# MoE blocks: a group's expert weights packed into one transfer with five buffers, and the down product two groups behind gate and up

### Which function is being tuned?

```python
# 64 experts, top 6, hidden 256, inner I=176, at most CAP=32 tokens per expert, 2048 tokens; all float32
scores = softmax(x @ gate_w.T); topk_w, topk_i = top_k(scores, 6)
buf = zeros(E, CAP + 1, H).at[flat_i, slot].set(x[token_ids])   # rows of each expert
g = einsum('ech,ehi->eci', buf, w_gate)
u = einsum('ech,ehi->eci', buf, w_up)
y = einsum('eci,eih->ech', silu(g) * u, w_down)
out = (y[flat_i, slot] * (flat_w * valid)[:, None]).reshape(T, 6, H).sum(axis=1)
out = out + silu(x @ sw_gate) * (x @ sw_up) @ sw_down           # shared expert, inner 352
x = x + 0.5 * out
```

### Which lines change?

The gate, up and down weights of a group lie in one DRAM array with 17,408 bytes per partition (2176 KB per group), and one transfer brings them. The 176 inner rows of down are laid out as 128 rows for each of four experts, and the other 48 rows at partitions 0 to 47 for even experts and 64 to 111 for odd ones, two experts side by side, zeros between. The hidden rows have 240 columns in place of 176: VectorE writes the last 48 twice, times a 0/1 mask for even and for odd slots, so that the second transpose has 112 rows, and the second part of the down product contracts over 112 rows. There are five buffers in place of four; to make room, router buffers now share memory with others. The down product and the split run two groups behind gate and up. In the first MoE block the load of group 3 is issued ahead of the router's last small transfers.

```diff
-INNER_SPLIT = (96, 80)
+MAIN = 128
+TAIL = INNER - MAIN
+ODD_TAIL = 64
+TAIL_ROWS = ODD_TAIL + TAIL
+GROUP_ROW = EPG * CHUNKS * SHARED + EPG * DIM + EPG // 2 * DIM
-WBUFS = 4
+WBUFS = 5
...
         def load_group(e, g):
             b = g % WBUFS
             if g >= WBUFS:
                 e.wait_ge(s["y"], base["y"] + g - WBUFS + 1)
-            e.dma_start(gu_w[b], a["expert_in"][g]).then_inc(s_w[b], 16)
-            for k, rows in enumerate(INNER_SPLIT):
-                e.dma_start(dn_w[b][0:rows, k], a[f"expert_out{k}"][g]).then_inc(s_w[b], 16)
+            e.dma_start(group_w[b], a["expert_rows"][g]).then_inc(s_w[b], 16)
...
             e.dma_start(table[TOKENS:TOKENS + 1], zrow).then_inc(s["rows"], 16)
+            if first:
+                load_group(e, 3)
             e.wait_ge(s["half"], base["half"] + 1)
...
-            for g in range(3 if first else WBUFS, GROUPS):
+            for g in range(4 if first else WBUFS, GROUPS):
                 load_group(e, g)
...
             def gate_up(g):
-                e.wait_ge(s_w[g % WBUFS], base[f"wb{g % WBUFS}"] + 48 * (g // WBUFS + 1))
+                e.wait_ge(s_w[g % WBUFS], base[f"wb{g % WBUFS}"] + 16 * (g // WBUFS + 1))
...
             def down(g):
...
-                for k, rows in enumerate(INNER_SPLIT):
+                for k, rows in enumerate((MAIN, TAIL_ROWS)):
                     for j in range(EPG):
+                        w = dn_tail[g % WBUFS][0:rows, j // 2, :] if k else dn_w[g % WBUFS][:, j, :]
                         ins = nc.tensor.matmul(bank[6][CAP * j:CAP * (j + 1), 0:DIM],
-                                               hT[g % 2][0:rows, k, CAP * j:CAP * (j + 1)],
-                                               dn_w[g % WBUFS][0:rows, k, j, :], start=(k == 0), stop=(k == 1))
+                                               hT[g % 2][0:rows, k, CAP * j:CAP * (j + 1)], w, start=(k == 0), stop=(k == 1))
...
-            for g in range(GROUPS + 1):
+            for g in range(GROUPS + 2):
                 if g < GROUPS:
                     gate_up(g)
-                if g >= 1:
+                if 1 <= g <= GROUPS:
                     hidden_T(g - 1)
                 if g + 1 < GROUPS:
                     rows_T(g + 1)
-                if g >= 1:
-                    down(g - 1)
+                if g >= 2:
+                    down(g - 2)
...
-                    nc.vector.tensor_tensor(hh[g % 2], sg[g % 2], bank[2 + g % 2][:, INNER:SHARED], ALU.mult
-                                            ).then_inc(s["h"], 1)
-                if g >= 1:
-                    split(g - 1)
+                    nc.vector.tensor_tensor(hh[g % 2][:, 0:MAIN], sg[g % 2][:, 0:MAIN], bank[2 + g % 2][:, INNER:INNER + MAIN], ALU.mult)
+                    for odd in range(2):
+                        lo = MAIN + ODD_TAIL * odd
+                        ins = nc.vector.scalar_tensor_tensor(out=hh[g % 2][:, lo:lo + TAIL], in0=sg[g % 2][:, MAIN:INNER],
+                                                             scalar=parity[:, odd:odd + 1], in1=bank[2 + g % 2][:, INNER + MAIN:SHARED],
+                                                             op0=ALU.mult, op1=ALU.mult)
+                    ins.then_inc(s["h"], 1)
+                if g >= 2:
+                    split(g - 2)
```

More of the change, by code:

```diff
@@ L285, in moe @@
         s, base = shared_sems("moe", dict(
-            w=7 * 16, wsh=64, rows=32, halfin=16, tokrow=32, logit=4, shmm=12, mt=2, tokt=1, xgt=GROUPS, gu=GROUPS, ht=GROUPS,
+            w=8 * 16, wsh=64, rows=32, halfin=16, tokrow=32, logit=4, shmm=12, mt=2, tokt=1, xgt=GROUPS, gu=GROUPS, ht=GROUPS,
             y=GROUPS, lgsb=5, exp=1, shg=12, shu=12, bufT=GROUPS, sg=GROUPS, hTsb=GROUPS, expin=1,
@@ L289, in moe @@
             xrow=16, sdm=8, sdx=8, seen=1, seent=1, pairs=1, **{f"gat{i}": 16 * (hi - lo) for i, (lo, hi) in enumerate(GATHERS)},
-            **{f"wb{b}": 48 * GROUPS // WBUFS for b in range(WBUFS)}))
+            **{f"wb{b}": 16 * len(range(b, GROUPS, WBUFS)) for b in range(WBUFS)}))
         sl = sems(tag, "oneh mix done")
@@ L300, in moe @@
         c = Carve()
-        gu_w = [c(EPG * CHUNKS * SHARED).rearrange("p (e k i) -> p e k i", e=EPG, k=CHUNKS) for _ in range(WBUFS)]
-        dn_w = [c(EPG * 2 * DIM).rearrange("p (k e d) -> p k e d", e=EPG, k=2) for _ in range(WBUFS)]
+        group_w = [c(GROUP_ROW) for _ in range(WBUFS)]
+        main_at = EPG * CHUNKS * SHARED
+        tail_at = main_at + EPG * DIM
+        gu_w = [w[:, 0:main_at].rearrange("p (e k i) -> p e k i", e=EPG, k=CHUNKS) for w in group_w]
+        dn_w = [w[:, main_at:tail_at].rearrange("p (e d) -> p e d", e=EPG) for w in group_w]
+        dn_tail = [w[:, tail_at:GROUP_ROW].rearrange("p (e d) -> p e d", e=EPG // 2) for w in group_w]
         hsT = xn[:].rearrange("p t d -> p (t d)")[:, 0:6 * BLOCK].rearrange("p (b c n) -> p b c n", b=2, c=3)
@@ L314, in moe @@
         yp = c(3 * GROUPS * DIM // 2, BF16).rearrange("p (k g d) -> p k g d", k=3, g=GROUPS)
-        c.at = max(c.at, end)
+        yp_end, c.at = c.at, end
+        gate = c(2 * P).rearrange("p (k e) -> p k e", k=2)
+        v8 = c(TILES * 8).rearrange("p (t e) -> p t e", t=TILES)
+        r8 = c(TILES * 8).rearrange("p (t e) -> p t e", t=TILES)
+        top32 = c(64)
+        best = c(CAP)
+        bestB = c(64)
+        tok = c(CAP)
+        tokrow = c(P, parts=GROUPS)
+        assert c.at <= yp_end
+        c.at = yp_end
         top = c.at
@@ L320, in moe @@
         prob = c(TILES * EXPERTS).rearrange("p (t e) -> p t e", t=TILES)
+        iota_n = c(TOKENS // 2)
+        zrow = c(ROW, parts=1)
         assert c.at <= end
@@ L329, in moe @@
         sg = [c(INNER) for _ in range(2)]
-        hh = [c(INNER) for _ in range(2)]
+        hh = [c(MAIN + TAIL_ROWS) for _ in range(2)]
         hT = [c(DIM).rearrange("p (k n) -> p k n", k=2) for _ in range(2)]
         yres = [c(DIM) for _ in range(2)]
-        gate = c(2 * P).rearrange("p (k e) -> p k e", k=2)
         sh_w = c(CHUNKS * 2 * SHARED).rearrange("p (k g i) -> p k g i", k=CHUNKS, g=2)
         sh_d = c(3 * DIM).rearrange("p (c d) -> p c d", c=3)
-        v8 = c(TILES * 8).rearrange("p (t e) -> p t e", t=TILES)
-        r8 = c(TILES * 8).rearrange("p (t e) -> p t e", t=TILES)
         esum = c(TILES)
         einv = c(TILES)
[L340 to L344, removed]
         tokp = c(GROUPS)
@@ L354, in moe @@
         junk = c(EPG)
-        iota_n = c(TOKENS // 2)
         iota_bf = c(P // 2, BF16)
@@ L359, in moe @@
         jmask = c(EPG)
-        zrow = c(ROW, parts=1)
+        parity = c(2)
         def load_group(e, g):
@@ L380, in sync @@
             for dst, src in ((iota_n, "iota_row"), (iota_bf, "iota_bf"), (tile_off, "tile_off"),
-                             (key_off, "key_off"), (jmask, "slot_mask"), (thresh, "pair_starts")):
+                             (key_off, "key_off"), (jmask, "slot_mask"), (parity, "slot_parity"), (thresh, "pair_starts")):
                 e.dma_start(dst, a[src]).then_inc(s["w"], 16)
@@ L409, in pe @@
             ln_pe(e)
-            e.wait_ge(s["w"], base["w"] + 7 * 16)
+            e.wait_ge(s["w"], base["w"] + 8 * 16)
             e.wait_ge(s["lgsb"], base["lgsb"] + 1)
@@ L500, in hidden_T @@
                     e.wait_ge(s["hTsb"], base["hTsb"] + g)
-                for k, rows in enumerate(INNER_SPLIT):
-                    lo = k * INNER_SPLIT[0]
-                    ins = nc.tensor.transpose(bank[1][0:rows, k * P:(k + 1) * P], hh[g % 2][:, lo:lo + rows], ident[:])
+                for k, rows in enumerate((MAIN, TAIL_ROWS)):
+                    ins = nc.tensor.transpose(bank[1][0:rows, k * P:(k + 1) * P], hh[g % 2][:, k * MAIN:k * MAIN + rows], ident[:])
                 ins.then_inc(s["ht"], 1)
@@ L589, in act @@
                         e.wait_ge(s["y"], base["y"] + g - 2)
-                    hi = INNER_SPLIT[0]
-                    nc.scalar.copy(hT[(g - 1) % 2][0:hi], bank[1][0:hi, 0:DIM]
+                    nc.scalar.copy(hT[(g - 1) % 2], bank[1][:, 0:DIM]
                                    .rearrange("p (k n) -> p k n", k=2)).then_inc(s["hTsb"], 1)
@@ L601, in dve @@
             nc.vector.memset(lg[:, :, EXPERTS:66], -BIG)
+            for h in hh:
+                nc.vector.memset(h[:, INNER:MAIN + ODD_TAIL], 0.0)
             nc.vector.memset(zrow, 0.0)
@@ L1796, in constants @@
     c["rope"] = np.stack([np.cos(angle), np.sin(angle)]).astype(f)
+    c["slot_parity"] = (np.arange(P)[:, None] // CAP % 2 == np.arange(2)[None, :]).astype(f)
     c["slot_mask"] = (np.arange(P)[:, None] // CAP == np.arange(EPG)[None, :]).astype(f)
@@ L1806, in host_arrays @@
     gu = np.concatenate([d.pop("L0_ffn_w_gate"), d.pop("L0_ffn_w_up")], axis=-1)
[L1807 to L1811, removed]
+    down = d.pop("L0_ffn_w_down").reshape(GROUPS, EPG, INNER, DIM)
+    rows = np.zeros((GROUPS, P, GROUP_ROW), np.float32)
+    main_at, tail_at = EPG * CHUNKS * SHARED, EPG * CHUNKS * SHARED + EPG * DIM
```

(6 more changed lines are left out.)

### Where does the old version spend its time?

One profiled execution on the slowest core, in us unless ns is written; L12 is line 12 of the kernel. 1 busy time (PEld: TensorE's weight loads), 2 busy tenths in 40 slices (PEclk: granted clock), 3 DMA queues, 4 the chain that ended last, 5 costly groups with the idle time before them and its releaser, 6 DMA issues.

```text
span 1547.5 us, 23126 instructions
## 1 busy us (share of the span) xinstructions
PE 1338.1 (86%) x7912; PEld 598.3 (39%) x7912; DVE 1055.9 (68%) x2271; ACT 705.7 (46%) x929; POOL 203.9 (13%) x243
## 2 busy tenths in 40 slices
PE   5975789989868679588999999999999999999977
PEld 3442378654325545262222322222222323223153
DVE  6442462573325768697888978887888888888065
ACT  2211102232110123544666666666666666667932
POOL 0420002015000037431000000000000000000012
PEclk9998999989978889698999999999999999999988
DMA  9499617033996002991422443134422443230011
GB/s 308 123 298 250 156 40 230 1 113 117 286 246 197 26 2 82 237 142 57 71 39 50 79 80 48 49 63 79 80 34 48 78 80 50 51 60 1 1 55 55
DMA packets 71450, 157.09 MB, mean 102 GB/s; under 512 B 14655, under 2 KB 51617, under 8 KB 64929
## 3 DMA queue, kind: packets, MB, share of 16 engines
q1 hardware_dynamic: 69802, 150.36, 41.3%
q0 software_dynamic: 1536, 5.24, 1.2%
HBM read 137.52 MB, written 17.84 MB: 100 GB/s over the span
## 4 chain that ended last, share of the span: by engine, by line
PE 64%; DVE 13%; DMA 13%; issue 5%; ACT 2%; POOL 1%; SPq 1%; DVEq 0%; ACTq 0%
PE psum L1396 15%; PE psum L1340 14%; PE psum L1384 13%; DMA area<-in_expert_out 11%; DVE area L1593 4%; PE psum L548 4%; PE psum L432 3%; PE psum L1008 2%; PE psum L826 2%; PE psum L492 1%; DVE xn L202 1%; PE psum L514 1%; PE psum L448 1%; PE psum L418 1%; PE psum L837 1%
## 5 line engine op out<-in xcount | busy, mean ns | idle before, releaser
L1593 DVE TENSOR_REDUCE area<-psum 128x1 f32<-128x512 f32 x1024 | 646.7, 685 | 113.9 <-PE psum L1340 104.5
L1522 ACT ACTIVATE area<-psum 128x1024 f32<-128x1024 f32 x512 | 500.6, 1023 | 242.3 <-PE psum L1384 242.1
L1340 PE MATMUL psum<-area 96*128 96x512 bf16 x1024 | 364.4, 392 | 39.3 <-DVE area L1593 27.3
L1384 PE MATMUL psum<-area 99*128 99x512 bf16 x1024 | 308.3, 384 | 14.5 <-issue 8.2
L1396 PE MATMUL psum<-area 128*32 128x512 f32 x2048 | 272.7, 605 | 1.0 <-ACT area L1522 1.0
L1340 PEld LDWEIGHTS psum<-area 96*128 96x128 bf16 x1024 | 99.4, 98 | 342.8 <-DVE area L1593 247.7
L1384 PEld LDWEIGHTS psum<-area 99*128 99x128 bf16 x1024 | 96.5, 99 | 128.6 <-issue 30.9
L1709 POOL TENSOR_TENSOR area<-area 128x16 f32<-128x16 f32 x16 | 3.6, 224 | 744.1 <-DVE area L1617 744.1
L492 PE MATMUL psum<-area 128*32 128x352 f32 x512 | 52.9, 537 | 53.0 <-DMA area<-in_expert_out 49.2
L585 ACT ACTIVATE area<-psum 128x176 f32<-128x176 f32 x32 | 10.2, 318 | 191.0 <-PE psum L492 191.0
L250 ACT COPY xnT<-psum 128x512 f32<-128x512 f32 x48 | 27.6, 587 | 131.8 <-PE psum L261 131.7
(11 more groups left out here) (227 smaller groups left out, 1375.0 us busy)
## 6 DMA issues: line engine op xcount, KB each, us to landing
area<-in_expert_in SPq DMA_DIRECT2D x32, 1408.0 KB, 15.3
area<-k_parts SPq DMA_DIRECT2D x96, 256.0 KB, 9.6
area<-v_ones SPq DMA_DIRECT2D x16, 1024.0 KB, 14.8
area<-in_expert_out SPq DMA_DIRECT2D x32, 384.0 KB, 16.8
area<-in_expert_out SPq DMA_DIRECT2D x32, 320.0 KB, 20.2
area<-q_parts SPq DMA_DIRECT2D x96, 64.0 KB, 2.3
dispatch_table<-xn SPq DMA_DIRECT2D x2, 2048.0 KB, 8.6
area<-in_L_ffn_switch_w SPq DMA_DIRECT2D x16, 256.0 KB, 4.3
```

Source lines behind the costliest of these rows:

```text
L1340: nc.tensor.matmul(bank[5 + (b + j) % 3], QS[b][0:STACK, h, qt * P:(qt + 1) * P], KS[b][0:STACK, h, kc * BLOCK:(kc + 1) * BLOCK], start=Tr ...
L1384: ins = nc.tensor.matmul(bank[h], KS[b][0:STACK_M, h, kt * P:(kt + 1) * P], QS[b][0:STACK_M, h, :], start=True, stop=True)
L1522: nc.scalar.activation(PT[kt % 2][:, 2 * pair:2 * pair + 2, :], psum[:, 2 * pair * 512:(2 * pair + 2) * 512].rearrange("p (h n) -> p h n", ...
L1593: nc.vector.tensor_reduce(mx[:, j // 4, j % 4:j % 4 + 1], bank[5 + (r + j) % 3], AX_X, ALU.max).then_inc(s["mxd"], 1)
```

### What were the times without the change?

| | before |
|---|---|
| median of 3 runs, us | 1543.3 (1538.21 to 1547.92) |
| profiled execution: own time / span, us | 1549.87 / 1547.5 |
| granted clock, mean | 0.944 |
| PE / PEld busy, us | 1338.1 / 598.3 |
| VectorE / ScalarE / GpSimd busy, us | 1055.9 / 705.7 / 203.9 |
| DMA | 157.09 MB in 71,450 packets, mean 102 GB/s |

### What did the forecast say?

The prediction took the DMA rate of weight loads to bound both expert loops: per block 12 x 8.4 = 101 us before, 11 x 6.5 = 72 after, counted as 25 us less, 50 in two; 1493 us, range 1474 to 1524.

### Did it help?

Run time went down by 3.6%.

| | before | after |
|---|---|---|
| median, us | 1543.2 (1538.21 to 1547.92) | 1488.79 (1483.81 to 1490.32) |
| ratio, 95% interval | | 0.9642 (0.9604 to 0.9680) |
| profiled execution: own time / span, us | 1549.87 / 1547.5 | 1483.81 / 1481.6 |
| granted clock, mean | 0.944 | 0.956 |
| expert loop, first block, us | 119.6 | 89.7 |

The expert loop is counted from the first gate/up product to the first matmul that mixes the outputs back (L548 before, L559 after). The two loops lost 29.9 and 29.7 us, 59.6 in all. The medians differ by 54.4 us, and the interval of the ratio stands for 49 to 61 us, so the loops account for the change of the whole kernel. (The spans differ by 65.9 us, but before's profiled execution lies above its median and after's is its fastest.)

The account below looks back on a forecast made before the run.

Parts of the forecast that it names:

- What bounded the kernel: Both MoE expert loops wait for weights; DMA rate, about 257 GB/s, sets 8.4 us a group, not latency or buffers.
- the slow stretches: Expert-weight loads: stretches of 200 to 230 GB/s alternating with 350 to 400, put down to the down transfers' 4,096-byte packets.
- The size of the rate: Expert loops after the change: 340 GB/s taken for the packed transfer, so 6.5 us a group.
- The fifth buffer: Expert loops: no deeper steady queue, but one more group before the loop is bound, 11 loads in a row instead of 12.
- The small terms: Expert loop: down product's 0.24 us copy wait a step goes, two short VectorE operations come in; both vanish beside transfers.
- The strongest way to the other side: Expert loads: one long-row transfer runs at 200 GB/s, 11.1 us a group, 21 us more per block, about 1585 us.

### Why the time fell, and where the prediction's reason was wrong

**The main cause.** A group is the expert weights of one step of the loop, 16 a block, and PE is the matrix engine, TensorE. The kernel before loaded the down weights with transfers that wrote 96 and 80 of the 128 partitions, and with them the DMA engines, busy all the time, moved 251 to 262 GB/s (120 to 150 us of the span). The changed kernel writes all 128 partitions, and they move 403 to 435 GB/s while fully busy. The expert loop had waited for weights in both MoE blocks; now PE limits it (79.9 of 89.7 us busy), and it fell from 119.6 and 119.1 us to 89.7 and 89.4. The proof: the old kernel with nothing changed but zero rows that pad the down transfers to 128 partitions took 1493.6 us in place of the 1550.8 of the kernel before, measured beside it (ratio 0.9651), though it moves 2432 KB a group in place of 2112. In the traces a 4,096-byte packet fell by it from a median of 287 to 159 ns, and an 11,264-byte packet of the gate/up transfer, which wrote 128 partitions all along, from 619 to 427 ns. The counter-proof: the changed kernel with a group cut into transfers to 48, 48 and 32 partitions, still in whole 17,408-byte rows, took 1636.2 us (one run).

**The time: right.** Forecast 1493 us, 1474 to 1524; measured 1488.8. Forecast 50 us less, measured 54.4 by the medians. In part this is luck: the one packed transfer made the packets longer and filled the partitions at once, so a wrong reason for the low rate still pointed the right way.

**What bounded the kernel: right.** The forecast read from the chain of waits that both expert loops wait for weights, that the DMA rate and not the buffers set the step of 8.4 us a group, and that a load is issued three steps ahead before and after. With four buffers and the old order put back beside the packed transfer, the kernel took 1487.3 us against 1488.8, and PE had no wait for weights.

**Why the rate was low: wrong.** The forecast said: "I take the slow stretches for the small packets." That is the step that failed. It had two readings of the slow stretches at hand, since the down transfers differ from the gate/up transfer both in the length of a run (4,096 against 11,264 bytes) and in the partitions written (96 and 80 against 128), and took one without testing it. With all 128 partitions written, runs of 11,264, 4,096 and 2,048 bytes in three transfers took 1489.7 us (one run) and moved 416 to 422 GB/s. Run length and number of transfers make no difference that shows here; packing a group into one transfer helped because its layout fills the partitions.

**The size of the rate: too low.** The sum took 340 GB/s, 6.5 us a group; the stretches with the DMA engines fully busy show 403 to 435, which is 5.1 to 5.5 us for 2.23 MB. It made no large error in the time, as PE took over as the limit: bare steps of 2.8 us, 5.7 us with a down piece. Both loops lost 30 us where the forecast had 25.

**The fifth buffer: sized wrong.** The forecast gave the extra group loaded early a worth of its own (12 loads in a row before, 11 after). It has none once PE is the limit: with four buffers and the old order the loops were 89.3 and 89.3 us. The load of group 3, which the first block issues earlier, was not taken out by itself.

**The small terms: right in sign, nil in time.** The down product's wait for its copied input, 0.24 us a step, did go; with the old order it came back as 7.7 us over both loops, and the loops were no longer. The forecast left out the end of the loop: with the down product two steps behind, three down products run behind the last gate/up product in place of two. The last two wait for VectorE and, in the first block, run at a granted clock of 0.50, 1.93 us each in place of 1.07. From the last gate/up product to the mixing the changed kernel needs 11.5 us in each block, and with the old order it needs 7.8 and 8.1 us. That gives back about 7 of the 7.7 us.

**The strongest way to the other side: did not come, but its price was near.** It put 200 GB/s and 11.1 us a group on one transfer of long rows. Not the long row does that, but few partitions: cut into transfers to 48, 48 and 32 partitions, the loads ran at 195 to 205 GB/s from 140 to 170 us, 11.2 and 11.3 us a group. That kernel took 1636 us, more than the 1585 forecast for such a rate: its loops were 31.4 and 35.3 us longer than before's, where the forecast had 21, and the first began 20.5 us later (90.8 in place of 70.3 us). Its chain of waits has 13.3 us for a small transfer of the routing and 12.2 us for the gather of the token rows in front of that loop, where the kernel before had 2.9 us for the gather.

**Partitions and ports.** Transfers to 48, 48 and 32 partitions moved 195 to 205 GB/s between 140 and 170 us, with the DMA share at 0.98 to 1.01 (176 to 207 GB/s in all stretches of 10 us from 100 to 220 us). The Trainium skill, page SBUF — State Buffer, section Door 1: The DMA port swizzle, says that "DMA bandwidth depends on **how many of the 16 SBUF ports your partitions reach**", and that partitions 0 to 63 reach only eight of them, for about 218 GB/s. By its table partitions 0 to 47 and 96 to 127 reach eight ports each and 48 to 95 twelve; the measured 195 to 205 GB/s lie near its 218. For the old transfers the table puts 64 of the 96 and of the 80 rows on eight ports; at its 27.2 GB/s a port that gives, as an estimate, 326 and 272 GB/s, above the 200 to 230 of the slow stretches before. So the direction agrees, and the size is not explained by the count of ports alone. That the packets to all 128 partitions were slow as well, 619 in place of 427 ns, is not explained by it either.

**Open.** Why a narrow transfer is slow was not tried: which partitions collide, if any do, and whether it is the ports reached or the way in which few rows a transfer are dealt to the 16 DMA engines. The runs separate the partitions written from run length and from the number of transfers, and no further.

### What carries over to other kernels?

A DMA busy share near 1 says that the engines are occupied, not that they are at their rate: it was 1.01 at 251 GB/s, 1.02 at 435 and 1.01 at 205. When a loop waits for loads at a full share, compare the GB/s of stretches and ask which transfers write fewer than all 128 partitions; padding them with zero rows changes a few lines and here was worth nearly as much as a new layout. Before adding buffers, count how many steps ahead a load is issued in either version, and look for what limits the loop once the loads keep up.

### What did the runs show of the hardware that was not expected?

- Padding to 128 partitions makes a transfer of more bytes faster: 15% more bytes a group (2432 against 2112 KB), and a first loop of 91.3 in place of 119.6 us.
- Narrow transfers came with slower packets in a wide one beside them: the 11,264-byte packets to all 128 partitions took a median of 619 ns beside transfers to 96 and 80 partitions and 427 ns beside transfers to 128.
- Runs of 2,048 and 4,096 bytes beside runs of 11,264 moved 416 to 422 GB/s back to back, as much as single transfers of 17,408-byte rows (403 to 435). The Trainium skill, page DMA: Bandwidth & Descriptors, section Bandwidth, advises to "Batch DMAs to ≥1 MiB for ≥75% of peak"; the 512 and 256 KB transfers here, in one queue with those of 1408 KB, show no loss (one run).
